# First layer: the projection of the states' inputs, its activations and scans placed between the second and third round of the h2 product

### What does this kernel compute?

```python
# state-space block, DI = 256, D_STATE = 16
h = x @ in_w.T + in_b
h = silu(depthwise_conv4(h) + conv_b)            # "hs" in the kernel
xp = h @ xp_w.T + xp_b                           # the projection of the states' inputs
a = exp(-exp(xp[..., :16]))
b = silu(xp[..., 16:]) * sum(h, axis=-1, keepdims=True)
state[t] = state[t-1] * a[t] + b[t]              # the scans
out = ys @ out_w.T + out_b
# MLP, hidden width 512
h = silu(x @ w1.T * w1_s) * (x @ w2.T * w2_s)
h = gelu(h @ h1.T * h1_s)
h = gelu(h @ h2.T * h2_s)
y = h @ w3.T * w3_s
```

### Which lines change?

In every block the projection is issued after round k = 1 of h2 instead of after the whole of it. On ScalarE its activations stand ahead of the square of the second norm, the gates' Tanh and the four Gelu activations of h2. On VectorE the scans and the two products ahead of them stand ahead of the second norm's deviations and diagonals (blocks 1 and 2) and of `best_two` (block 3). The PSUM bank of the projection is taken in the new order.

```diff
             for m in range(KC):
                 take_slot(("h2", i, m), a_g2.sem, a_g2.at(i, m + 1))
+            take_slot(("xp", i, 0), a_ex.sem, a_ex.at(i, 4))
             if i == NBLK - 1:
                 take_slot(("gate", 0, 0), b_gz, 1)
             if len(next_norms(i)) == 2:
                 slot_norm(next_norms(i)[1])
-            take_slot(("xp", i, 0), a_ex.sem, a_ex.at(i, 4))
             take_slot(("w3", i, 0), a_res.sem, a_res.at(i, 1))
...
+            def state_inputs(i):
+                pe.wait_ge(a_hs.sem, a_hs.at(i, DC))
+                to = open_slot("xp", i, 0)[0:96]
+                for k in range(DC):
+                    mm = pe.matmul(to, xp_w[:, k], hs[:, k], start=(k == 0), stop=(k == DC - 1))
+                mm.then_inc(a_xp.sem, 1)
...
                         if k == KC - 1:
                             mm.then_inc(a_h2.sem, 1)
+                    if k == 1:
+                        state_inputs(i)
                     if k == 1 and len(ahead_of) == 2:
                         centre(*ahead_of[1])
...
                 if len(ahead_of) == 2:
                     squares_mean(*ahead_of[1])
-
-                pe.wait_ge(a_hs.sem, a_hs.at(i, DC))
-                to = open_slot("xp", i, 0)[0:96]
-                for k in range(DC):
-                    mm = pe.matmul(to, xp_w[:, k], hs[:, k], start=(k == 0), stop=(k == DC - 1))
-                mm.then_inc(a_xp.sem, 1)
...
                 for m in range(DC):
                     act.wait_ge(a_conv.sem, a_conv.at(i, m + 1))
                     act.activation(hs[:, m], conv[:, m], ACT.Silu, bias=col("conv_b", m)).then_inc(a_hs.sem, 1)
-                if len(ahead_of) == 2:
-                    squared(*ahead_of[1])
-                if i == NBLK - 1:
-                    gates_in(1, 0, NT - NCH)
-                for m in range(KC):
-                    act.wait_ge(a_h2.sem, a_h2.at(i, m + 1))
-                    act.activation(g2[:, m], slot_bank("h2", i, m), ACT.Gelu,
-                                   scale=col("h2_s", m)).then_inc(a_g2.sem, 1)
-
                 act.wait_ge(a_xp.sem, a_xp.at(i, 1))
...
                 act.activation(ssm[0:NST, 0], ssm[0:NST, 0], ACT.Exp, scale=-1.0).then_inc(a_ex.sem, 1)
+                if len(ahead_of) == 2:
+                    squared(*ahead_of[1])
+                if i == NBLK - 1:
+                    gates_in(1, 0, NT - NCH)
+                for m in range(KC):
+                    act.wait_ge(a_h2.sem, a_h2.at(i, m + 1))
+                    act.activation(g2[:, m], slot_bank("h2", i, m), ACT.Gelu,
+                                   scale=col("h2_s", m)).then_inc(a_g2.sem, 1)
+
...
                 normalised(*ahead_of[0])
-                if len(ahead_of) == 2:
-                    deviations(*ahead_of[1])
-                    diagonals(*ahead_of[1])
                 if i == NBLK - 1:
                     dve.wait_ge(p_pool, P_POOL)
                     scores(1, slot_bank("gate", 0, 0), 0, NT - NCH)
-                    best_two(1, 0, NT - NCH)
-
                 dve.wait_ge(a_ex.sem, a_ex.at(i, 4))
...
                     dve.tensor_tensor_scan(ssm[0:NST, 4, s], ssm[0:NST, 0, s], ssm[0:NST, 3, s], 0.0,
                                            ALU.mult, ALU.add).then_inc(a_y.sem, 1)
+                if len(ahead_of) == 2:
+                    deviations(*ahead_of[1])
+                    diagonals(*ahead_of[1])
+                if i == NBLK - 1:
+                    best_two(1, 0, NT - NCH)
```

### What did one profiled run look like?

One profiled execution on the slowest core, in us unless ns is written; L12 is line 12 of the kernel. 1 busy time (PEld: TensorE's weight loads), 2 busy tenths in 40 slices (PEclk: granted clock), 3 DMA queues, 4 the chain that ended last, 5 costly groups with the idle time before them and its releaser, 6 DMA issues.

```text
span 688.4 us, 13480 instructions
## 1 busy us (share of the span) xinstructions
PE 622.5 (90%) x5423; PEld 411.0 (60%) x5423; DVE 422.0 (61%) x775; ACT 308.3 (45%) x613; POOL 253.9 (37%) x193
## 2 busy tenths in 40 slices
PE   3998999899899899799789999999999999897696
PEld 1443644344244365456467878877778887665485
DVE  1331160360441317896876996986879788859594
ACT  1444234534343554355245545665455665144151
POOL 1090000000300003888862134642404912588851
PEclk9999799999699989999989999999999999798579
DMA  7950000000000000100262511642513621011101
GB/s 254 306 176 0 16 1 0 15 1 0 15 1 0 0 16 8 42 28 29 89 221 72 155 47 48 186 125 63 153 48 106 183 84 33 6 44 28 52 16 47
DMA packets 40349, 46.66 MB, mean 68 GB/s; under 512 B 9672, under 2 KB 25696, under 8 KB 39904
## 3 DMA queue, kind: packets, MB, share of 16 engines
q1 hardware_dynamic: 38240, 41.61, 19.7%
q0 software_dynamic: 2048, 4.20, 2.1%
HBM read 36.29 MB, written 9.50 MB: 67 GB/s over the span
## 4 chain that ended last, share of the span: by engine, by line
PE 69%; DVE 13%; POOL 9%; issue 3%; ACT 3%; DMA 2%; POOLq 0%; SPq 0%; DVEq 0%; ACTq 0%
PE ps L838 9%; PE ps L775 8%; PE ps L787 8%; PE ps L941 6%; PE ps L904 4%; PE ps L912 4%; PE ps L1007 4%; PE ps L949 3%; PE ps L864 3%; PE ps L991 3%; POOL got L650 3%; POOL small L625 2%; PE ps L764 2%; PE ps L761 2%; PE ps L765 2%
## 5 line engine op out<-in xcount | busy, mean ns | idle before, releaser
L625 POOL TENSOR_TENSOR small<-small 128x8 f32<-128x8 f32 x32 | 52.2, 1645 | 124.2 <-DVE small L1604 124.1
L583 POOL TENSOR_TENSOR small<-small 128x4 f32<-128x4 f32 x8 | 8.8, 1099 | 218.9 <-DVE small L1424 218.9
L941 PEld LDWEIGHTS ps<-wst,work 64*64 64x64 f32 x1792 | 54.0, 144 | 23.9 <-DVE wst L1638 13.6
L669 POOL TENSOR_TENSOR small<-small 128x8 f32<-128x8 f32 x32 | 52.3, 1652 | 38.5 <-DVE small L1596 38.5
L941 PE MATMUL ps<-wst,work 64*64 64x64 f32 x1792 | 57.7, 231 | 7.5 <-ACT work L1241 2.7
L775 PE MATMUL ps<-work,l 128*128 128x512 f32 x128 | 56.6, 595 | 0.0
L787 PE MATMUL ps<-work,l 128*128 128x512 f32 x128 | 56.2, 593 | 0.0
L1294 ACT ACTIVATE work<-ps,b1t 128x128 f32<-128x128 f32 x156 | 44.5, 368 | 22.8 <-PE ps L904 22.8
L1262 ACT ACTIVATE sq<-ps 128x512 f32<-128x512 f32 x32 | 19.1, 597 | 70.5 <-PE ps L941 70.5
L638 POOL DMA_INDIRECT xs_dram<-wtile,pos x32 | 45.4, 1418 | 9.8 <-issue 9.8
L949 PE MATMUL ps<-l,mats 64*64 64x512 f32 x224 | 38.1, 710 | 8.1 <-DVE sq L1610 8.1
(11 more groups left out here) (223 smaller groups left out, 1371.6 us busy)
## 6 DMA issues: line engine op xcount, KB each, us to landing
wtile<-in_mw SPq DMA_DIRECT2D x48, 256.0 KB, 3.1
got<-in_mw SPq DMA_DIRECT2D x30, 256.0 KB, 3.1
xs_dram<-ybuf SPq DMA_DIRECT2D x1, 2560.0 KB, 12.8
xg<-xs_dram SPq DMA_DIRECT2D x10, 256.0 KB, 4.0
ys_dram<-ybuf SPq DMA_DIRECT2D x10, 256.0 KB, 3.6
l<-in_h SPq DMA_DIRECT2D x2, 1024.0 KB, 7.8
x_sb<-in_xT SPq DMA_DIRECT2D x4, 256.0 KB, 4.6
x_dram<-x_sb SPq DMA_DIRECT2D x4, 256.0 KB, 2.4
```

What stands on the lines that cost most here:

```text
L625: pool.tensor_tensor(small[:, 240 + 8 * p:248 + 8 * p], small[:, 224 + 8 * p:232 + 8 * p], small[:, 384:392], ALU.pow).then_inc(q_r.sem, 1)
L669: pool.tensor_tensor(small[:, 16 + 8 * p:24 + 8 * p], small[:, 8 * p:8 * p + 8], small[:, 384:392], ALU.pow).then_inc(z_r.sem, 1)
L941: mm = pe.matmul(ps[64 * b:64 * b + 64, at:at + HD], x[r, q, fr:fr + CH], w(r, b, q), start=False, stop=True, skip_group_check=True)
```

### What were the times without the change?

| | us |
|---|---|
| median of 3 runs | 692.44 (690.07 to 695.4) |
| the profiled execution's own time | 690.29 |
| its span in the profile | 688.4 |
| TensorE matmul busy | 622.5 (90%) |
| VectorE busy | 422.0 (61%) |
| ScalarE busy | 308.3 (45%) |
| GpSimd busy | 253.9 (37%) |

### What was expected?

TensorE was taken to bound the kernel in the first layer. From 692.4 us, less 12.3 us of waits and 16 us of clock, plus 0.5 us of new wait, came 664.6 us, predicted as 665 us, range 659 to 675 us.

### What happened to the run time?

Run time went down by 3.8%.

The kernel after takes 667.26 us (median of 9 runs, 666.63 to 673.48) against 694.71 us for the kernel before in the same comparison: a ratio of 0.9622, interval 0.9588 to 0.9656, so about 26 us less by the ratio and 27.4 us by the two medians. The profiled execution took 668.46 us with a span of 666.7 us, 21.7 us less than the span of before.

What follows compares the result with a forecast made beforehand.

Steps and rivals of the forecast that it cites:

- the clock's share: Behind the first layer's four waits: another 16 us go if the granted clock no longer falls.
- the 3.1 us that were missing per block: First layer, output product of the states: its wait for the two scans, about 3.1 us per block, 12.4 us in all.
- all waits to go: First layer's four blocks: two h2 rounds, 6.87 us, cover the chain, so all four waits go: -12.3 us.
- the case that the small products hold the clock low: Behind the first block: small products may hold the clock low by themselves, leaving some 4 us of the 16 us.
- 0.5 us for the spread product in block 2: Block 2: deviations moved behind the scans may make the spread product wait about 0.5 us.
- The rival way in which the time would have ended slower: Inside or just after h2: TensorE waits over 3.1 us per block, clock falling as before: about 698 us; slower: chance 0.02.

Runs made afterwards that it cites:

- the long fillers: Kernel before, order unchanged, TensorE's waits filled with seven 128x512 products (five in block 1) whose result is overwritten: 688.76 us, ratio 0.9927.
- the filled kernel: Kernel before, order unchanged, TensorE's waits filled with three 128x512 products (two in block 1) whose result is overwritten: 678.57 us, ratio 0.9801.

### Why was the prediction right?

**Main cause.** The change takes away the one wait that TensorE had in each block of the first layer, and with it the low clock behind the wait; each is worth 12 us. The waits of the output product for the scans went from 12.4 us to 0.0 (0.4 us came elsewhere), and the same work behind them takes 12.2 us less. The time fell from 694.71 to 667.26 us, ratio 0.9622; forecast were 665 us, with 659 to 675 us as the range. That the fall of 27.8 us in the forecast lies so close to the 27.4 us between the medians is in part luck: in the profiled executions waits and clock of the first layer make up 24.2 us, and the forecast had the clock's share 3.8 us too high.

**The waits are covered.** The forecast compared two rounds of the h2 product, 6.87 us, with the 3.1 us that were missing per block and expected all waits to go, which they did. In block 1 the scans now end 6.3 us before they are wanted. The cover counts only if ScalarE's order moves as well: with the move made on TensorE alone the kernel took 691.59 us (ratio 0.997) and kept 12.2 us of waits, since the projection then lay ready while ScalarE still had the Gelu activations of h2 ahead of it in its list. With ScalarE's order moved too, and VectorE's still the old one, the kernel took 675.06 us and its waits were 2.4 us; these two kernels differ in nothing but ScalarE's order.

**The clock is the other half, and the wait sets it.** The forecast read from the rows of before that the clock fell behind each wait, and gave this 16 us. With the order of the kernel before and the waits filled with products whose result is thrown away, the time fell to 678.57 us (ratio 0.9801, interval 0.973 to 0.9873): the output product started no earlier in block 0, and the last centring product of the first layer 10.6 us earlier. The Trainium skill, "TensorE: Matmul & The Clock Gate", section "What's actually happening", says that the throttled state is the default and that activity releases it; the trace agrees, with a granted clock of 0.50 behind the last wait of before (the 1.2 GHz level) and 1.00 in the same place after (2.4 GHz). With the waits filled to their ends, the clock stayed at 1.00 behind three of the four, with the same products behind them, so it is the wait that brings it down there.

**The term that was mis-sized.** The forecast took the work behind the four waits at full clock and so got 16 us: 4.8 us for block 0, and 1.7, 6.5 and 3.0 us for the others. Measured are 1.4, 1.7, 6.2 and 2.8 us. The miss is block 0, where 24 small products (128 columns, one or two) follow the output product: without a wait the clock still fell among them, to 0.73 over 12.5 us. With these products cut to three it stayed at 1.00, and the window shrank by 8.0 us to 4.50 us (one run). The length of the fall varies: in the kernel with VectorE's old order, whose list is the same in block 0, that work took 10.9 us and not 12.5. The forecast had named the case that the small products hold the clock low, but kept the full 16 us in its sum; some 4 us should have come off.

**VectorE's order.** The forecast added 0.5 us for the spread product in block 2, which would have to wait because the deviations now stand behind the scans. The wait measured 0.4 us, but not for that reason, so here the size was right by luck. The scans end at 160.2 us and the deviations wait for TensorE's product until 162.1 us; and with VectorE's old order the wait is the same 0.4 us. What brings it is the move on TensorE: before, the projection's 1.8 us lay between that product and the spread product, and now only w3 does (3.43 us), while the deviations and diagonals end 3.9 us after that product, the diagonals taking 2.6 us. From VectorE's timeline of the kernel after:

```profile
158.90 1.26 DVE L1553 TENSOR_TENSOR_SCAN work<-work 16x256 f32<-16x256 f32 x2
162.14 0.16 DVE L1427 TENSOR_SCALAR small<-ps 128x4 f32<-128x4 f32 x1 [1.98 <-PE ps L718]
```

What the forecast did not see is what VectorE's order is worth: with the old order and the rest of the change the kernel took 675.06 us (ratio 0.974), some 8 us more than the full change. The scans then stand behind the diagonals, the output product of block 2 waits 1.9 us, and the clock behind it is 0.51 for 11 us. So the new order costs no wait and keeps one away that would have brought the clock down.

**ScalarE's order.** The rival way in which the time would have ended slower was a wait inside or behind h2 because the chain, with a table switch more, now precedes the Gelu activations. The number of table loads is the same, five in a block. In block 1 the Gelu table loads behind the chain, until 112.2 us, and the w3 product took 3.54 us instead of 3.43: a cost of 0.1 us. The Trainium skill, "ScalarE: Activation LUTs", section "What ACT_TABLE_LOAD costs", gives about 1283 ns for a load whatever the set, and the trace agrees with 1.28 us for the Exp and the Gelu set; but for that 0.1 us the loads lie beside TensorE's work.

**What stays open.** In the profiled runs the lead is 24.7 us at the end of the first layer and 26.1 us at the last update of the states (672.6 to 646.5 us), and 21.7 us at the end. The last stretch took longer, 20.2 instead of 15.8 us, at a clock of 0.67 over its last 19.7 us against 0.97 over the last 15.4 us of before. Such a slow end isn't tied to the change: over the last 20 us the clock was 0.67 also in the kernel with the order of before and the long fillers, and 0.96 both in the kernel with VectorE's old order and in the one with the small products cut. What decides it stays open, and with it the part of the 27.4 us that lies outside the first layer. Single runs of the kernel before spread from 690.07 to 698.59 us.

### What carries over to other kernels?

A short wait of TensorE costs more than its length when the clock falls behind it: here 12 us of waits had another 12 us hanging on them. A chain over several engines gets cover only if every engine on it takes its link early: moved on TensorE alone it brought nothing clear (ratio 0.997, interval 0.9937 to 1.0004), and without VectorE's part it lacked 8 us. And where work of many small products follows, read its clock in the trace before counting on full speed there.

### What did the runs show of the hardware?

- The clock falls behind quite short waits: behind 1.9 us it was 0.51, behind 2.4 us 0.64; behind a wait of 0.5 us it stayed at 1.00, and behind the rests of up to 0.7 us in the filled kernel it stayed at 1.00 for the products right behind them, though in block 2 it fell 5.3 us after the rest.
- Series of small products can bring the clock down with no wait at all: 0.73 over block 0's end, and 0.80 in two rounds of h2 behind 24 matmul records of 24 columns in one run where it had stayed at full speed in the others (8.65 against 6.96 us).
- One float32 product of 128x512 takes 0.86 us at full clock and is two matmul records in the profile: 14 for seven products, 6.01 us in all. The profile gives 592 ns as the mean of one, since they overlap.
- The four diagonals of 128x128 on VectorE take 0.87 us alone (block 1) and 2.60 us while GpSimd splits the tokens (block 2), from the timelines of the kernel after:

```profile
115.76 0.87 DVE L1432 TENSOR_SCALAR got<-mats,small 128x128 f32<-128x128 f32 x4 [1.13 <-POOL small L583]
```

```profile
163.42 2.60 DVE L1432 TENSOR_SCALAR got<-mats,small 128x128 f32<-128x128 f32 x4 [1.12 <-POOL small L583]
```

```profile
163.34 0.61 POOL L611 CAST xb_s<-xn 128x512 fp32r<-128x512 f32 x1
164.03 1.32 POOL L613 TENSOR_TENSOR xb_s<-xn,xb_s 128x512 fp32r<-128x512 f32 x1
```

  The Trainium skill, "Advanced Engine Details and Errata", section "Mode Summary", says that the second Vector port is shared with GpSimd and that the two block each other in the two-port modes. The trace agrees in that the slow ones are those beside GpSimd's work; no run here tells the port from another cause.
